# Softmax attention stage: VectorE's and TensorE's side work moved to other chunks of a batch

## What was changed

Side work is issued behind other chunks; no instruction's work changes. On DVE the logits are read before the normalisation (both at chunk 2), the statistics of batch n + 4 go from chunk 4 to 21, the second rest from 8 to 9, the second division from 10 to 11 and the first from 20 to 21, the split of the maxima from 12 to 11, and the placement (`aim`) from after the maximum of chunk 15 to before it. On PE the second projection goes from chunk 7 to 8, the turns of the sums from 9 to 10 and 19 to 20, the turn of the quotients from 11 to 12, the values' projection from 21 to 22, and the router's turn from chunk 23 to chunk 0 of the next batch. ACT and POOL follow in part.

```diff
--- before.py
+++ after.py
@@ -2038,6 +2038,8 @@
             for n in range(B):
                 for c in range(PASS):
                     keep(n, c)
+                    if n > 0 and c == 20:
+                        route.power(pool, n - 1)
                     if n > 2 and c < 10 and c % 2 == 0:
                         route.scatter(pool, n - 3, 3 + c // 2)
                     if n > 1 and c == (16 if n + 1 < B else 8):
@@ -2046,13 +2048,11 @@
                         route.scatter(pool, n - 2, (c - 18) // 2)
                     if n == B - 1 and c > 8 and c % 2 == 1:
                         route.scatter(pool, n - 2, (c - 9) // 2)
-                    if n > 0 and c == 20:
-                        route.power(pool, n - 1)
                     if n + 2 < B and c == 8:
                         low_part(n + 2, 0)
-                    if n + 2 < B and c == 10:
+                    if n + 2 < B and c == 11:
                         low_part(n + 2, 1)
-                    if n + 4 < B and c == 16:
+                    if n + 4 < B and c == 23:
                         power(n + 4)
 
         @block.scalar
@@ -2158,7 +2158,7 @@
                         if c == 8:
                             middle_part(n + 2, 0)
                             high_part(n + 2, 1)
-                        if c == 10:
+                        if c == 11:
                             middle_part(n + 2, 1)
                     if c == 12 and n > 0:
                         copy_aT(n - 1)
@@ -2168,12 +2168,14 @@
                         drain(n, 0)
                     if c == 17 and n + 1 < B:
                         spread_maxima(n + 1, 0)
-                    if c == 21 and n + 1 < B:
+                    if c == 22 and n + 1 < B:
                         copy_v(n + 1)
                     if c == 22 and n > 0:
                         route.apply(act, n - 1)
                         route.repeat(act, n - 1)
-                    if c == 23 and n > 0:
+                    if c == 0 and n > 1:
+                        route.copy_xT(act, n - 2, bank[HALF_B])
+                    if c == 23 and n == B - 1:
                         route.copy_xT(act, n - 1, bank[HALF_B])
             drain(B - 1, 1)
             route.exponent(act, B - 2)
@@ -2343,6 +2345,9 @@
                     if n + 1 < B:
                         first_scores(n + 1, c)
                     values_at(n, c)
+                    if c == 0 and n > 1:
+                        pe.wait_ge(v_copied.sem, v_copied.at(n))
+                        route.turn(pe, n - 2, bank[HALF_B])
                     if c == 1 and n > 1:
                         route.gate(pe, n - 2, bank[HALF_B])
                     if c == 3:
@@ -2352,26 +2357,23 @@
                             turn_x(n + 2)
                         if c == 5:
                             project(n + 2, 0)
-                        if c == 7:
+                        if c == 8:
                             project(n + 2, 1)
                     if n > 0:
-                        if c == 9:
+                        if c == 10:
                             turn_sums(n - 1, 1)
-                        if c == 11:
+                        if c == 12:
                             turn_back(n - 1)
                         if c == 17:
                             output(n - 1)
                     if c == 13 and n + 1 < B:
                         turn_maxima(n + 1, 0)
-                    if c == 19:
+                    if c == 20:
                         turn_sums(n, 0)
-                    if c == 21 and n + 1 < B:
+                    if c == 22 and n + 1 < B:
                         project_v(n + 1)
-                    if c == 23 and n > 0:
-                        if n + 1 < B:
-                            pe.wait_ge(v_copied.sem, v_copied.at(n + 1))
-                        else:
-                            pe.wait_ge(divided.sem, divided.at(n, 2))
+                    if c == 23 and n == B - 1:
+                        pe.wait_ge(divided.sem, divided.at(n, 2))
                         route.turn(pe, n - 1, bank[HALF_B])
             for c in range(LAG):
                 values_at(B, c)
@@ -2480,31 +2482,31 @@
                     split_maxima(0, 0)
             for n in range(B):
                 for c in range(PASS):
+                    if n > 1 and n + 1 < B and c == 15:
+                        route.aim(dve, n - 2, bank[HALF_A])
                     if n + 1 < B:
                         maximum(n + 1, c)
                     if c == 0:
                         split_maxima(n, 1)
+                    if n > 1 and c == 2:
+                        route.read_logits(dve, n - 2, bank[HALF_B])
                     if n + 3 < B and c == 2:
                         apply(n + 3)
-                    if n + 4 < B and c == 4:
-                        stats(n + 4)
                     if n + 2 < B:
                         if c == 6:
                             rest_part(n + 2, 0)
-                        if c == 8:
+                        if c == 9:
                             rest_part(n + 2, 1)
-                    if c == 10 and n > 0:
+                    if c == 11 and n + 1 < B:
+                        split_maxima(n + 1, 0)
+                    if c == 11 and n > 0:
                         divide(n - 1, 1)
-                    if c == 12 and n + 1 < B:
-                        split_maxima(n + 1, 0)
                     if n > 1:
-                        if c == 2:
-                            route.read_logits(dve, n - 2, bank[HALF_B])
                         if c == 4:
                             route.choose(dve, n - 2)
                         if c == 7:
                             route.gates(dve, n - 2)
-                        if c == (15 if n + 1 < B else 7):
+                        if n == B - 1 and c == 7:
                             route.aim(dve, n - 2, bank[HALF_A])
                     if n == B - 1 and c == 13:
                         route.early_table(dve)
@@ -2513,8 +2515,10 @@
                     if c == 19 and n > 0:
                         dve.wait_ge(added.sem, added.at(n - 1))
                         route.stats(dve, n - 1)
-                    if c == 20:
+                    if c == 21:
                         divide(n, 0)
+                    if n + 4 < B and c == 21:
+                        stats(n + 4)
             route.read_logits(dve, B - 2, bank[HALF_B])
             route.choose(dve, B - 2)
             divide(B - 1, 1)
```

## The program it belongs to

```python
def _L0_attn_b_ref(batch, W_qkv, ...):
    qkv = sn_dense(batch, W_qkv, u_qkv, sigma_qkv)
    q, k, v = jnp.split(qkv, 3, axis=-1)
    q, k, v = (split_heads(q), split_heads(k), split_heads(v))
    att = jnp.einsum('bhqd,bhkd->bhqk', q, k) * hd ** (-0.5)
    att = jnp.where(causal[None, None] == 0, big_neg, att)
    att = jax.nn.softmax(att, axis=-1)
    x = jnp.einsum('bhqk,bhkd->bhqd', att, v)
    x = x.transpose(0, 2, 1, 3).reshape(b, n, d)
    return sn_dense(x, W_proj, u_proj, sigma_proj)

def _L0_ffn_ref(h, Wr, W1, W2):
    g = jax.nn.softmax(h @ Wr, axis=-1)
    top2_w, top2_idx = jax.lax.top_k(g, 2)
    ...

x = x + _L0_attn_b_ref(_layernorm(x, axis=-1), ...)
x = x + _L0_ffn_ref(_layernorm(x, axis=-1), ...)
```

## Baseline

| What | us |
|---|---|
| Time, median of 3 runs | 1617.44 (1610.92 to 1617.8) |
| The profiled execution's own time | 1614.75 |
| Its span | 1613.0 |
| PE, DVE, ACT, POOL busy over the whole span | 1290.3, 1044.5, 816.6, 850.1 |
| One batch of the softmax stage (562.3 to 604.7 us) | 42.40 |
| In it PE, DVE, ACT, POOL busy | 36.51, 33.95, 28.52, 22.85 |
| In it PE from the start of chunk 23's scores to their end (597.51 to 598.34 us) | 0.83 |

### One profiled run, no edit

One profiled execution on the slowest core, in us unless ns is written; L12 is line 12 of the kernel. 1 busy time (PEld: TensorE's weight loads), 2 busy tenths in 40 slices (PEclk: granted clock), 3 DMA queues, 4 the chain that ended last, 5 costly groups with the idle time before them and its releaser, 6 DMA issues. The chain is left out here.

```text
span 1613.0 us, 33458 instructions
## 1 busy us (share of the span) xinstructions
PE 1290.3 (80%) x11130; PEld 837.7 (52%) x11130; DVE 1044.5 (65%) x3079; ACT 816.6 (51%) x1378; POOL 850.1 (53%) x1271
## 2 busy tenths in 40 slices
PE   4785889847988888868996488889899986775778
PEld 3664889812333333337996233334455555543556
DVE  3676545467788877845554868686676625766977
ACT  1452223212666666652332167677555556675665
POOL 3367564434435555565654667677543305665543
PEclk9986999955999999988999579999999998998889
DMA  6201222266223333042323100000000000000001
GB/s 177 58 29 48 78 82 76 65 139 126 73 74 83 84 85 85 17 128 72 96 72 95 53 1 1 2 1 1 2 2 2 2 2 1 1 1 1 1 1 53
DMA packets 86292, 79.40 MB, mean 49 GB/s; under 512 B 11775, under 2 KB 76159, under 8 KB 85824
## 3 DMA queue, kind: packets, MB, share of 16 engines
q1 hardware_dynamic: 72290, 55.07, 13.7%
q0 software_dynamic: 8640, 17.84, 3.4%
q10 hardware_dynamic: 5196, 4.35, 1.3%
HBM read 45.94 MB, written 31.28 MB: 48 GB/s over the span
## 5 line engine op out<-in xcount | busy, mean ns | idle before, releaser
L1431 ACT ACTIVATE grp_pt<-ps 128x1024 f32<-128x1024 f32 (+2 forms) x320 | 244.6, 800 | 194.4 <-PE ps L1510 111.3
L2431 DVE TENSOR_REDUCE soft_mx<-ps 128x2 f32<-128x1024 f32 (+3 forms) x256 | 201.3, 818 | 58.8 <-PE ps L2234 57.9
L2112 ACT ACTIVATE arena<-ps 128x768 f32<-128x768 f32 (+1 forms) x192 | 167.0, 881 | 98.4 <-PE ps L2267 83.6
L1022 POOL DMA_INDIRECT products<-moe_product,moe_rows_in x142 | 137.1, 965 | 120.0 <-DVE moe_product L1115 106.5
L1039 ACT ACTIVATE moe_hid<-ps 128x512 f32<-128x512 f32 x142 | 84.8, 597 | 202.6 <-PE ps L1068 202.6
L2013 POOL TENSOR_SCALAR_AFFINE_SELECT arena<-arena 128x256 f32<-128x256 f32 (+1 forms) x192 | 92.5, 485 | 143.8 <-ACT arena L2112 143.0
L1068 PE MATMUL ps<-moe_rT,moe_W_now 128*128 128x128 f32 x1136 | 156.2, 282 | 11.1 <-DVE moe_rT L1107 6.1
L1068 PEld LDWEIGHTS ps<-moe_rT,moe_W_now 128*128 128x128 f32 x1136 | 143.1, 198 | 13.6 <-DVE moe_rT L1107 10.5
L1530 PE MATMUL ps<-grp_pt,grp_vpad 128*32 128x160 f32 (+4 forms) x2048 | 144.3, 391 | 3.6 <-POOL grp_pt L1372 3.6
L841 POOL DMA_INDIRECT sorted_rows<-route_row,route_target x128 | 127.3, 994 | 34.2 <-issue 30.2
L1372 POOL TENSOR_SCALAR_AFFINE_SELECT grp_pt<-grp_pt 128x256 f32<-128x256 f32 (+1 forms) x192 | 104.6, 553 | 61.5 <-ACT grp_pt L1431 60.3
(11 more groups left out here) (361 smaller groups left out, 2845.0 us busy)
## 6 DMA issues: line engine op xcount, KB each, us to landing
moe_rows_in<-sorted_rows SPq DMA_DIRECT2D x142, 65.0 KB, 1.9
route_stacks<-soft_scratch_k SPq DMA_DIRECT2D x32, 192.0 KB
arena<-products SPq DMA_DIRECT2D x8, 512.0 KB, 7.3
soft_scratch_q<-soft_parts SPq DMA_DIRECT2D x16, 192.0 KB, 2.8
route_stacks<-soft_scratch_q SPq DMA_DIRECT2D x32, 96.0 KB
arena<-products SPq DMA_DIRECT2D x4, 768.0 KB, 13.0
soft_scratch_k<-soft_parts SPq DMA_DIRECT2D x15, 192.0 KB, 2.9
products<-moe_product,moe_rows_in POOLq DMA_INDIRECT x142, 2.3
```

The source lines that it names most:

```text
L1022: pool.indirect_dma_start(k.products, bass.IndirectOffsetOnAxis(rows_in[:, s % RING, DEST_COL:DEST_COL + 1].bitcast(U32), 0), product[:, s ...
L1431: act.activation(at.pair(pt[:, s % 2, :], pair, seg)[:, :, 0:w], ring[(chunks_before(m) + c) % 2][:, :, 0:w], ACT.Exp, scale=scale).then_i ...
L2112: act.activation(LATENT.pair(pt[:, s % 2, :], pair, seg)[:, :, 0:w], ring[second_turn(n, c) % RING3][:, :, 0:w], ACT.Exp, scale=scale).the ...
L2431: ins = dve.tensor_reduce(mx[:, tile, half, :, r], ring[first_turn(n, d) % RING3][:, :, at:at + keys], AX.X, ALU.max)
```

## Measured

The kernel now needs 1.6% more time.

The changed kernel takes 1642.51 us (median of 9 runs, 1632.19 to 1647.76) against 1616.85 us for the kernel before in the same comparison (10 runs). The ratio is 1.0158 with a 95% interval of 1.013 to 1.0186: the change makes the kernel 1.6% slower, about 26 us. The profiled execution took 1647.44 us, with a span of 1645.7 us, so it is one of the longer ones.

The account below looks back on a forecast made before the run. TensorE was taken to bound the softmax stage (busy 36.51 of a batch's 42.40 us). Removing 18 to 22 us of waits against 12 us of new stall nets 6 to 10 us: 1617.4 minus about 8 gives 1609 us, range 1597 to 1621.

Parts of the forecast that it names:

- the new stall at the batch's end: TensorE before the next batch's first plain scores: stands about 2.5 us waiting for chunk 23's exponential, in six batches.
- ScalarE's chain of 3.6 us: At a batch's end: values' copy 0.66 us, then normalisation through chunk 23's exponential 3.0 us, together about 3.6 us.
- the price of that stall: At batch ends: about 2 us per batch is new, as 0.4 us replaces an existing wait; 12 us over six batches.
- the short waits: TensorE before late side-work operands: five kinds cost 18.7 us over six batches; 18 to 22 us taken as removable in all.
- The strongest way to a slower kernel: Moved waits reappear one chunk later for the maxima, batch-end stall stays whole: about 1629 us; slower by over 0.5%, chance 0.18.
- VectorE take some of the gain back: Chunks 18 to 21: statistics, addition and division crowd on VectorE, taking back some of the 6 to 10 us net gain.

## Review

### Why the prediction was wrong

**The main cause.** The forecast was 1609 us; the kernel took 1642.5 us. The time rose by 26 us because the values' projection and its copy now come one chunk later, and ScalarE does that copy ahead of the router's normalisation and of the batch's last exponential. TensorE stands still for 2.4 to 2.6 us at each of five batch ends, and behind that wait its granted clock falls to 0.50 for 3.4 to 10.2 us, mostly 7 us. Moving only that copy behind the batch's last exponential brought the kernel from 1642.5 to 1618.3 us; making only the moves at the batch's end in the kernel before raised it from 1615.1 to 1635.4 us. A smaller cost came from the middle of the batch, told below.

**Right: the new stall at the batch's end.** It was forecast at about 2.5 us from ScalarE's chain of 3.6 us against TensorE's 0.83 us and a few tenths; it measured 2.36 to 2.64 us. Only the number of batches was one too many: it was forecast for six and stood in five, as the last batch makes no plain scores for a next one.

**Wrong: the price of that stall.** The prediction charged the idle time alone, about 2 us a batch and 12 us in all, and summed every duration at full clock. That is the term that failed. The clock fell behind every one of the five long stalls and behind two waits in mid batch, and was at half for 41 us of the stage in the profiled run, against none up to 711 us in the kernel before. Half of 41 us, about 20 us, is an estimate of the extra time that the work done in them needs. TensorE's busy time bears it out: in the stage it was 22.3 us more for the same instructions, while its idle time grew by only 8.1 us. With the stalls kept as long but filled with matmuls that add zero, the clock stayed up behind all five, low time fell from 41 to 13.7 us and the stage in the profiled run was 13.2 us shorter; the median fell to 1635.3 us, which by itself is not clear of the spread.

**Missed: a collision in mid batch.** The prediction took the earlier split of the maxima as a pure gain and had no term for what it meets. But it came ahead of the division on VectorE and met GpSimd's subtraction of 1.17 us, itself moved one chunk later: its first instruction took 1.14 us in place of 0.17, and the turn of the quotients waited 1.9 us in each of five batches. Putting the split back behind the division took the changed kernel from 1642.5 to 1634.2 us, within overlapping intervals; with the values' copy already behind the last exponential the same edit took it from 1618.3 to 1606.4 us, clear of the spread. With the split left early and GpSimd's subtraction two chunks later the kernel took 1608.0 us in place of 1618.3, so the collision carries most of this cost. The Trainium skill, SBUF — State Buffer, "Who interferes with whom", says that VectorE's `tensor_scalar` in its two-port mode and GpSimd's instructions exclude each other for the whole instruction. The trace agrees: in all six batches in which the two met, the instruction started less than 0.1 us behind GpSimd's and ended within 0.05 us of its end, and with GpSimd's work two chunks later it took at most 0.18 us. In which mode VectorE ran it, the trace does not show.

**Partly right: the short waits were worth removing.** The forecast was 18 to 22 us removed and a net gain of 8 us after the stall's 12. The forecast waits did go, and with the copy moved behind the last exponential and the split behind the division the kernel took 1606.4 us, 8 us under the one before. So the gain without the two new waits is about 8 us, not 20. In the profiled runs that kernel's stage was 10.5 us shorter than the kernel before's (317.8 against 328.3 us): TensorE's idle time in it fell by 14.4 us, from 49.5 to 35.1, but its busy time rose by 3.9 us, from 278.9 to 282.7. The idle time fell by less than forecast, in part because the wait for the split maxima was back in that kernel (3.3 us between 440 and 690 us) and the waits for exponentials grew from 3.7 to 11.8 us. Why the busy time rose was not resolved.

**The rivals named.** The strongest way to a slower kernel was named with its time, 1629 us: the removed waits reappear as waits for the maxima, beside a whole stall. The time went past it, and by another way. The waits for the maxima did not grow (1.4 us between 440 and 690 us, 1.6 before); it was the clock and the collision that carried it there. The forecast also let VectorE take some of the gain back, as its work crowds late in the batch; the same 1.4 us show no price for that.

One batch adds up roughly. In the changed kernel the batch from 596.27 us on lasts 47.9 us, and 40.9 us in the kernel of 1606.4 us, 7.0 us less. TensorE's waits in that batch, with 2.64 us of stall and 1.93 us for the quotients, add up to 6.7 us against 2.7 us, which gives 4.0 us; half of the 6.8 us at half clock gives 3.4 us; together 7.4 us.

### What to carry to other kernels

Price a wait of TensorE twice: its own length, and the work behind it at half clock if the clock falls. Waits of 0.4 to 1.1 us spread over the batch left the clock at 1.00 here, while one of 1.9 or 2.6 us often halved it, and in two kernels three waits of 0.50, 0.64 and 1.01 us close together did too. So gathering short waits into one long one can lose even where the sum of idle time hardly changes: with the moves at the batch's end alone, TensorE's idle time in the stage went from 49.5 to 52.6 us and the kernel's time from 1615.1 to 1635.4 us. When a consumer moves by a chunk, check, on every engine that works in order, what it still has to do ahead of the result that is needed next: here one ScalarE copy, written ahead of the router's normalisation and of one exponential, was worth 24 us.

### What the runs showed that was not expected

- The clock fell behind all five waits of 2.4 to 2.6 us in the changed kernel, but only behind four of five in each of two other kernels: the one with the split put back and the one before with the moves at the batch's end alone. It fell behind four of five waits of 1.9 us in the kernel with only the values' copy moved behind the last exponential, for 3.4 us each. In those two other kernels it also fell for 10.2 us at the start of the last batch, behind waits of 0.50, 0.64 and 1.01 us within 3.2 us; the changed kernel has like waits there (0.50, 0.65 and 1.01 us) and kept 1.00. In the kernel before and the two fastest ones (1606.4 and 1608.0 us), whose longest waits in the stage are 1.1 us up to its very last one, it stayed at 1.00 from 430 to 703 us. Why one wait lets it fall and a like one does not is left open.
- The times of the changed kernel spread over 15.6 us (1632.19 to 1647.76 us, 9 runs). Those of the kernel with only GpSimd's subtraction and the values' copy moved, whose clock stayed up through the stage, spread over 8.8 us (10 runs), and those of the kernel with only the copy moved, whose clock fell four times, over 4.3 us (10 runs). So the falls of the clock alone do not set the spread; its cause is open.
- An instruction of 32 elements per partition on VectorE can last 1.14 us in place of 0.17 when it meets a GpSimd subtraction of 512 elements, while VectorE's reduction of 1024 elements from PSUM took 1.22 us beside the same subtraction in the kernel before and 1.23 us without it.
